# A fused two-layer transformer kernel: the first image is loaded ahead of the weights, and half of the weights a turn later

## What was changed

- SyncE no longer waits for `zeroed` at its start: it issues the first three sixths of image 0 first, and goes on with the turns.
- The weight loads are split. 38 (all of L0, plus the six bias rows) are issued by ScalarE's queue after a wait for `zeroed`, before ScalarE's wait for the constants. The other 22 (L1) are issued by SyncE at the start of its turn 1, ahead of that turn's stages, and counted in a new semaphore `later_in`, for which ScalarE, VectorE and TensorE wait at the start of turn 2.
- VectorE's waits and preparations move from ahead of all turns to the start of turn 0, so pool.0 to pool.5 of image 0 come before them.
- The waits for `weights_ready` move to ScalarE's first a0 and TensorE's first pr0. TensorE still waits for the constants and for the 38 loads at its start, and GpSimd for the 38 loads behind its constants.

```diff
@@ sync
-            sp.wait_ge(zeroed, 4)
-            with nc.allow_non_contiguous_dma(reason="vectors onto partitions, once"):
-                for dst, src in loads:
-                    sp.dma_start(dst, src).then_inc(weights_in, 16)
             for k in range(NSLOT):
                 sp.dma_start(img[:, k, :], img_dram[0, :, k, :]).then_inc(image_in[k], 16)

             def program(t):
+                if t.it == 1:
+                    sp.wait_ge(zeroed, 4)
+                    with nc.allow_non_contiguous_dma(reason="vectors onto partitions, once"):
+                        for dst, src in later_loads:
+                            sp.dma_start(dst, src).then_inc(later_in, 16)
...
@@ scalar
+            act.wait_ge(zeroed, 4)
+            with nc.allow_non_contiguous_dma(reason="vectors onto partitions, once"):
+                for dst, src in loads:
+                    act.dma_start(dst, src).then_inc(weights_in, 16)
             act.wait_ge(consts_ready, CONSTS)
-            act.wait_ge(weights_ready, 1)
...
             def program(t):
+                if t.it == 2:
+                    act.wait_ge(later_in, 16 * len(later_loads))
...
                     elif name == "a0":
+                        if t.image(stage) == 0 and k == 0:
+                            act.wait_ge(weights_ready, 1)
...
@@ vector
-            dve.wait_ge(weights_in, 16 * len(loads))
-            dve.wait_ge(consts_ready, CONSTS)
...
+            def prepare():
+                dve.wait_ge(consts_ready, CONSTS)
+                dve.wait_ge(weights_in, 16 * len(loads))
...
             def program(t):
+                if t.it == 0:
+                    prepare()
+                elif t.it == 2:
+                    dve.wait_ge(later_in, 16 * len(later_loads))
...
@@ tensor
             pe.wait_ge(weights_in, 16 * len(loads))
-            pe.wait_ge(weights_ready, 1)
             def program(t):
+                if t.it == 2:
+                    pe.wait_ge(later_in, 16 * len(later_loads))
...
                     elif name == "pr0":
+                        if n == 0:
+                            pe.wait_ge(weights_ready, 1)
```

More of the change, by code:

```diff
@@ L266, in early_fusion @@
         vector_step, pool_step = sem("vector_step"), sem("pool_step")
-        weights_in, zeroed, consts_ready, weights_ready = (sem(x) for x in (
-            "weights_in", "zeroed", "consts_ready", "weights_ready"))
+        weights_in, later_in, zeroed, consts_ready, weights_ready = (sem(x) for x in (
+            "weights_in", "later_in", "zeroed", "consts_ready", "weights_ready"))
         image_in = [sem(f"image_in{i}") for i in range(NSLOT)]
@@ L296, in early_fusion, with load_later @@
         loads = []
+        later_loads = []
         def load(dst, src):
             loads.append((dst, src))
+        def load_later(dst, src):
+            later_loads.append((dst, src))
         for c, name in ((S_Q, "s_q"), (S_K, "s_k"), (S_V, "s_v"), (S_ATT, "s_attn"), (S_AFT, "s_after")):
@@ L311, in early_fusion @@
         load(w_qk0[:, :, :], chan(ins["L0_attn_Wqkv"][:, 0:2 * D]))
-        load(w_qk1[:, :, :], chan(ins["L1_attn_qkv_w"][:, 0:2 * D]))
+        load_later(w_qk1[:, :, :], chan(ins["L1_attn_qkv_w"][:, 0:2 * D]))
         load(w_v0[:, :, :], chan(ins["L0_attn_Wqkv"][:, 2 * D:3 * D]))
-        load(w_v1[:, :, :], chan(ins["L1_attn_qkv_w"][:, 2 * D:3 * D]))
-        for dst, name in ((w_p0f, "L0_attn_Wproj"), (w_p1, "L1_attn_proj_w")):
+        load_later(w_v1[:, :, :], chan(ins["L1_attn_qkv_w"][:, 2 * D:3 * D]))
+        for put, dst, name in ((load, w_p0f, "L0_attn_Wproj"), (load_later, w_p1, "L1_attn_proj_w")):
             wp = ins[name].rearrange("(g j d) n -> j d g n", g=NG, d=HD)
             for j in range(4):
-                load(dst[HP * j:HP * j + HD, :, :], wp[j])
+                put(dst[HP * j:HP * j + HD, :, :], wp[j])
         for i, name in enumerate(("L0_attn_bproj", "L0_ffn_bv", "L0_ffn_bo", "L0_ffn_bf2", None, "L1_attn_proj_b")):
@@ L332, in early_fusion @@
         for i in range(2):
-            load(b_qk1[:, i, :], ins["L1_attn_qkv_b"][i * D:(i + 1) * D].rearrange("(k p) -> p k", p=KC))
+            load_later(b_qk1[:, i, :], ins["L1_attn_qkv_b"][i * D:(i + 1) * D].rearrange("(k p) -> p k", p=KC))
         for i, name in enumerate(("gate", "up")):
-            load(w_gu[:, :, 0, i, :], chan(ins[f"L1_ffn_shared_{name}"]))
+            load_later(w_gu[:, :, 0, i, :], chan(ins[f"L1_ffn_shared_{name}"]))
             for e in range(3):
-                load(w_gu[:, :, e + 1, i, :], chan(ins[f"L1_ffn_routed_{name}"][e]))
+                load_later(w_gu[:, :, e + 1, i, :], chan(ins[f"L1_ffn_routed_{name}"][e]))
         for e in range(NEXP):
-            load(w_dn[:, e, :, :], (ins["L1_ffn_routed_down"][e - 1] if e else ins["L1_ffn_shared_down"]).rearrange(
+            load_later(w_dn[:, e, :, :], (ins["L1_ffn_routed_down"][e - 1] if e else ins["L1_ffn_shared_down"]).rearrange(
                 "(c p) n -> p c n", p=128))
-        load(w_router[:, :, :], chan(ins["L1_ffn_router_w"]))
-        load(b_router[:, :], ins["L1_ffn_routing_bias"].partition_broadcast(TC))
+        load_later(w_router[:, :, :], chan(ins["L1_ffn_router_w"]))
+        load_later(b_router[:, :], ins["L1_ffn_routing_bias"].partition_broadcast(TC))
         load(ao[MIX + 1:MIX + 2, :], ins["L0_ffn_bm"].rearrange("(a n) -> a n", a=1))
@@ L686, in once @@
                 dve.wait_ge(vector_step, setup[0])
[L689 to L703, removed]
@@ L704, in _ @@
-            once(v.tensor_copy(w_p0[:, 2, :, :], w_p0r))
-            v.tensor_copy(col(NOTE), col(TMP)).then_inc(weights_ready, 1)
+            def prepare():
+                dve.wait_ge(consts_ready, CONSTS)
+                dve.wait_ge(weights_in, 16 * len(loads))
+                for dst, src in ((R_Q, S_Q), (R_K, S_K), (R_V, S_V)):
+                    once(v.reciprocal(col(dst), col(src)))
+                once(v.tensor_scalar(col(TMP), col(S_ATT), float(T), None, ALU.mult))
+                once(v.reciprocal(col(TMP), col(TMP)))
+                once(v.tensor_tensor(col(C_P), col(S_Q), col(S_K), ALU.mult))
+                once(v.tensor_scalar(col(C_P), col(C_P), col(TMP), HD ** -0.5, ALU.mult, ALU.mult))
+                once(v.reciprocal(col(TMP), col(S_AFT)))
+                once(v.tensor_tensor(col(C_O), col(S_ATT), col(S_V), ALU.mult))
+                once(v.tensor_tensor(col(C_O), col(C_O), col(TMP), ALU.mult))
+                once(v.tensor_scalar(col(N_BR), col(BR), -1.0, None, ALU.mult))
+                once(v.tensor_copy(w_p0[:, 0, :, :], w_p0f))
+                once(v.tensor_tensor(w_p0r, w_p0f, w_p0[:, 0, :, :], ALU.subtract))
+                once(v.tensor_copy(w_p0[:, 1, :, :], w_p0r))
+                once(v.tensor_tensor(w_p0r, w_p0r, w_p0[:, 1, :, :], ALU.subtract))
+                once(v.tensor_copy(w_p0[:, 2, :, :], w_p0r))
+                v.tensor_copy(col(NOTE), col(TMP)).then_inc(weights_ready, 1)
```

## The computation

```
h = concat(pool(x) @ channel_weights, txt)
h = h + L0_attn(layernorm(h))      # quantised attention, 12 heads
h = h + L0_ffn(layernorm(h))       # routed attention on 41 chosen tokens, a mixing path, a gelu FFN
h = h + L1_attn(layernorm(h))      # plain softmax attention, 12 heads
h = h + L1_ffn(layernorm(h))       # one shared and three routed silu experts, the best two of three
```

## Baseline

| | us |
|---|---|
| median of three runs | 4869.73 |
| the profiled execution, whole | 4867.58 |
| its span, from the first to the last instruction | 4865.9 |
| TensorE busy | 4159.1 (85% of the span) |
| VectorE busy | 2695.0 (55%) |
| ScalarE busy | 1762.4 (36%) |
| GpSimd busy | 416.9 (9%) |

### Profiler output for the unedited kernel

The page is one execution under the profiler, slowest core; times in us unless marked ns, Lnnn a source line. Parts: engine busy times, 40 slices in busy tenths (PEclk is TensorE's granted clock), DMA queues, the critical chain, the costliest instruction groups (busy, mean ns, idle before and its releaser), DMA issues.

```text
span 4865.9 us, 70034 instructions
## 1 busy us (share of the span) xinstructions
PE 4159.1 (85%) x27744; PEld 3253.4 (67%) x27744; DVE 2695.0 (55%) x7217; ACT 1762.4 (36%) x2774; POOL 416.9 (9%) x523
## 2 busy tenths in 40 slices
PE   2778888889888888888888888898888888888888
PEld 1556667677666776666677666677667677666666
DVE  2446555555655555655555656555656555655443
ACT  1224333334333344333334333334333333433332
POOL 2100011000001000001000001010001010001000
PEclk8668888888888888879888889888888988888888
DMA  4111111101111101101101111101111101111000
GB/s 112 32 25 34 32 26 36 31 22 33 32 26 36 36 17 34 35 22 36 34 19 34 35 22 36 36 18 33 36 29 29 36 21 29 36 25 16 13 13 4
DMA packets 154045, 147.12 MB, mean 30 GB/s; under 512 B 64359, under 2 KB 132026, under 8 KB 153722
## 3 DMA queue, kind: packets, MB, share of 16 engines
q1 hardware_dynamic: 153722, 142.64, 13.7%
HBM read 87.28 MB, written 7.91 MB: 20 GB/s over the span
## 4 chain that ended last, share of the span: by engine, by line
PE 63%; DVE 18%; SPq 5%; ACT 4%; DMA 4%; issue 3%; POOL 3%; POOLq 0%; DVEq 0%; ACTq 0%
PE area_a L1023 12%; PE area_n L1031 11%; PE area_b L1023 8%; PE area_m L1031 7%; SPq L451 4%; PE area_n L1248 4%; DMA k1s<-scratch 3%; PE area_n L1055 3%; DVE mx L927 3%; PE area_m L1198 3%; ACT pT_both L655 2%; PE area_b L1046 2%; PE area_a L1106 2%; DVE xn L730 2%; DVE scratch L938 1%
## 5 line engine op out<-in xcount | busy, mean ns | idle before, releaser
L927 DVE TENSOR_REDUCE mx<-area_n 91x1 f32<-91x273 f32 x1152 | 465.2, 432 | 273.7 <-PE area_n L1248 259.1
L1248 PE MATMUL area_n<-k1s,q1s 96*91 96x273 bf16 x1152 | 352.8, 364 | 226.1 <-DVE mx L927 124.2
L1031 PE MATMUL area_n<-w_dn,hid 128*91 128x192 f32 x2304 | 493.9, 379 | 41.3 <-DVE mrow L932 33.5
L1031 PEld LDWEIGHTS area_n<-w_dn,hid 128*91 128x91 f32 x2304 | 425.9, 190 | 89.4 <-issue 55.1
L1023 PE MATMUL area_a<-xT,w_gu 96*128 96x273 f32 x1536 | 409.0, 409 | 66.5 <-DVE y L887 38.2
L1023 PE MATMUL area_b<-xT,w_gu 96*128 96x273 f32 x1536 | 435.8, 431 | 0.0
L1248 PEld LDWEIGHTS area_n<-k1s,q1s 96*91 96x91 bf16 x1152 | 147.6, 146 | 399.0 <-DVE mx L927 229.3
L1023 PEld LDWEIGHTS area_a<-xT,w_gu 96*128 96x128 f32 x1536 | 283.9, 193 | 149.4 <-DVE y L887 48.0
L1023 PEld LDWEIGHTS area_b<-xT,w_gu 96*128 96x128 f32 x1536 | 308.2, 206 | 70.7 <-issue 0.5
L600 ACT ACTIVATE pa<-area_a,scal 91x820 bf16<-91x820 f32 x192 | 180.3, 939 | 313.5 <-PE area_a L1106 278.8
L990 DVE SCALAR_TENSOR_TENSOR outb<-area_n,cwt,outb 91x192 f32<-91x192 f32 x288 | 102.0, 407 | 272.9 <-PE area_n L1031 272.9
(11 more groups left out here) (242 smaller groups left out, 7776.7 us busy)
## 6 DMA issues: line engine op xcount, KB each, us to landing
img<-in_x SPq DMA_DIRECT2D x192, 392.0 KB, 3.5
q1s<-scratch SPq DMA_DIRECT2D x192, 102.4 KB, 3.4
k1s<-scratch SPq DMA_DIRECT2D x192, 102.4 KB, 4.5
out<-outb SPq DMA_DIRECT2D x32, 204.8 KB
q0s<-scratch SPq DMA_DIRECT2D x128, 25.6 KB, 3.8
k0s<-scratch SPq DMA_DIRECT2D x128, 25.6 KB, 2.2
pooled<-pooled_dram SPq DMA_DIRECT2D x128, 9.2 KB
tokens<-in_txt SPq DMA_DIRECT2D x32, 57.8 KB
```

The costliest lines, as they stand in the source:

```text
L927: v.tensor_reduce(mx[:, k:k + 1], N[0:TC, k % 2, 0:T], AX.X, ALU.max)\
L1031: last = mm(by_token(x)[:, c, :], lhs(i, c), w_, start=(i == 0), stop=(i == len(w) - 1))
L1248: mm(N[0:TC, k % 2, 0:T], q1s[0:SROWS, hh, c * TC:(c + 1) * TC], k1s[0:SROWS, hh, :], start=True, stop=True).then_inc(full["N"], 1)
```

## Expected

TensorE was taken to bound the whole span, behind a serial head with saturated DMA engines. -37.6 us in the head and +14.5 us in turn 1 gave -23.1 us: 4847 us, range 4830 to 4862.

## Timing with the edit

Change in run time: -0.66%.

The changed kernel takes 4837.07 us (median of six runs, 4834.1 to 4844.55) against 4870.25 us for the kernel before, run beside it: ratio 0.9934, 95% interval 0.992 to 0.9948. Two repeats on other occasions gave 0.9959 (0.9944 to 0.9975) and 0.9946 (0.9927 to 0.9966). Forecast were 4847 us and a range of 4830 to 4862. The profiled execution took 4839.18 us with a span of 4837.5 us, 28.4 us less than before.

A forecast was written before the change was run, and what follows sets the result against it.

The forecast's parts named there:

- Part 1: Head before turn 0: image and 38 weights overlap, so n0s starts at 33.7 instead of 71.31 us, 37.6 us less.
- ScalarE's 38 issues end at 19.9 us: Head: at 0.466 us per issue, ScalarE finishes issuing the early weight loads at 19.9 us.
- The chain of the image: Head: image 0's loads, reductions and sums' trip through DRAM let TensorE's first product start at 27.5 us.
- Part 2: Start of turn 1: its text waits behind 22 loads, 4.13 MB, on SyncE's queue; n0s is 14.5 us late.
- rival (a): Turn 1: the text isn't held by the later loads, or only by their issue; 4832 to 4841 us, chance 0.18.
- Nor does the stall cost clock: Turn 1: the wait for the text makes TensorE's first product no slower than its 3.96 us; no cost.
- Steady turns aren't touched: Later turns and the tail: the change leaves their lengths as they were, adding nothing to the sum.
- The sum, -23.1 us: Whole kernel: 37.6 us gained in the head less 14.5 us lost in turn 1, giving 4847 us.
- (b): Head: image and weights delay each other on saturated engines; net -14 to -18 us, about 4854; chance 0.20 with another case.
- (c): Head: ScalarE issues slowly, at 1.93 us each the kernel is 31 us slower, 4900 us; chance 0.05.

The follow-up runs named there:

- text-first: The changed kernel with SyncE issuing the 22 later loads behind turn 1's text instead of ahead of it: 4834.12 us, ratio 0.9937.
- the delayed one: The changed kernel with four loads of one sixth of image 0, one after the other, ahead of SyncE's first work: 4855.15 us, ratio 0.9984.
- the first with the refill later: The text-first kernel with image 1's first three sixths issued behind turn 0's text, first of two runs: 4821.03 us, ratio 0.9923.

## Review

### Why the prediction was right

The time lay in the range, though the first gain, 33 us, is 10 us above the forecast one. Of the two likely outcomes, a gain under or over 24.3 us (0.5%), it was the one with the lower chance: 0.66% at first (0.43 had been given to a gain over 0.5%, 0.52 to one that can't be told from no change). The repeats, 0.41% and 0.54%, stand on both sides of that line.

- *Part 1, 37.6 us: mechanism right, size too large.* Measured 33.8. The weights were put at 27.5 us and came at 31.3. The mis-sized term is the rate: of the two stretches in the earlier trace rows the sum took the faster, 276 GB/s, while the new head moved 231 to 239 GB/s; 6.6 MB (2.98 of weights, nine sixths) at 235 are 28 us from about 3 us on. Why the rate was lower was not shown; the packets differ: 2.98 MB in 6530 packets on the new queue (456 bytes each), 1.66 MB in 1276 packets (1.3 KB each) in the old stretch. "ScalarE's 38 issues end at 19.9 us" failed with it: they began at 0.37 to 0.48 us each, near SyncE's 0.466, but lengthened to 2.69 us, so the last started at 24.55 us. Without the refill's 1.2 MB it started at 20.27 and 21.13 us. The chain of the image was mis-sized as well, 27.5 us against 32.49 us, for the sums' 9.7 us to DRAM, but did not bind: `prepare` ahead of n0s was last, as said, by 0.7 us and not 1.7.
- *Part 2, 14.5 us: right.* Measured 14.6, released by the text. The closeness is in part chance: SyncE's block of issues started 42.5 us after n0s of turn 0, where the sum has 43.2 us (114.47 - 71.31), and from there to n0s of turn 1 were 19.5 us, where the sum has 18.6. The text-first run shows the cause, and rival (a), in which the text isn't held, falls.
- *"Nor does the stall cost clock": wrong in its result, though not for the stall.* Turn 1 lost 4.2 us, most of it in k1 and the product behind it at the lower level, and 1.2 and 2.9 us in the changed kernel's other two profiles. Three runs without a stall lost as much and two did not, and the delayed one had the stall without the loss (100.9 us from n0s to turn 2's text). The prediction's row, the first product, was too little: it takes 3.96 us before and after, and the products behind it are what varies. In the twelve profiles the loss goes with the moment at which the clock rises in turn 1: 13.2 to 13.8 us after n0s in the five that take 100.3 to 100.9 us from n0s to turn 2's text (both of the kernel before, text first, the first with the refill later, and the delayed start), 14.2 to 16.2 us in the seven that take 101.7 to 105.1 us. What moves that moment stays open.
- *"Steady turns aren't touched": right for the kernel, not for a profile.* Their lengths are drawn in each execution, which moved the first pair of spans by 13.5 us, more than either term was off. The sum, -23.1 us, lies near the -24.9 us of all runs, partly by luck: 33.8 - 14.6 and the clock's loss give 14.9 to 18.6 us by turn 2's text, where the prediction had some 23.
- *Rivals (b) and (c).* The head was slower for the reason (b) gives, bytes on shared engines, but by 3.8 us and not by the 5 or more that it priced. ScalarE's price per issue was SyncE's, so (c) falls.

### What to carry to other kernels

A deferred load isn't free where its queue has something small that the next stage needs: look for the first transfer behind it, and put that ahead. Moving bytes out of a saturated head pays about what they cost there, as long as they don't hold up something later: 4.13 MB were worth 17.8 us in the head, of which the stall left 3.2. So ask of each transfer in the head whether it is needed yet; here the next image's refill was worth some 4 us (n0s of turn 0 at 33.8 and 34.8 us without it, at 36.9 to 40.0 us in the five profiles with the same head and the refill). And where turns are of two lengths by the clock, judge an edit to the head by the marks of the trace and many runs, not by one pair of spans.

### What the runs showed of the hardware that was not expected

- Late in a long row of loads, with the DMA share at 1.02 to 1.10, the issue of a DMA lengthens on ScalarE as on SyncE, from 0.47 to 2.69 us on ScalarE and to 2.06 us on SyncE in the rows above, and the next issue of that engine begins only when it ends.
- A 58 KB text behind 4.13 MB on the same queue landed 5.2 us after its issue, 19.5 us after the first of the 22 loads was issued; 37 KB of sums took 9.7 us behind 1.2 MB of image with weights on the other queue, 4.5 us without the image.
- The same turn, with the same busy time on VectorE and ScalarE to within 0.2 us, takes 143.5, 146.5 or 153.3 us, as the granted clock over it is 0.87, 0.85 or 0.80 in the rows above, and the order changes from execution to execution of one kernel.
